# A gated cross-attention and mixture-of-experts block on one core: weights split in pieces, key sums on GpSimd, a new order in the last pair, routed weights' parts moved

**Profiler page.** The page is one execution under the profiler, slowest core; times in us unless marked ns, Lnnn a source line. Parts: engine busy times, 40 slices in busy tenths (PEclk is TensorE's granted clock), DMA queues, the critical chain, the costliest instruction groups (busy, mean ns, idle before and its releaser), DMA issues.

```text
span 515.9 us, 9237 instructions
## 1 busy us (share of the span) xinstructions
PE 484.8 (94%) x3447; PEld 347.0 (67%) x3447; DVE 347.1 (67%) x620; ACT 289.1 (56%) x419; POOL 345.4 (67%) x275
## 2 busy tenths in 40 slices
PE   1699999999999999999999999999899889999997
PEld 0566766667666666766666676666568667877885
DVE  3865668557557766666876566676876886669663
ACT  3364556555673556567355656644775654565553
POOL 4443657794598499659749965943769685946663
PEclk9999999999999999999999999999999999999999
DMA  8600000500510240060024006402704200000000
GB/s 292 162 1 1 3 1 8 75 1 1 68 16 1 30 54 1 1 80 3 3 31 53 1 1 80 143 1 38 121 0 54 29 0 22 0 22 0 1 21 22
DMA packets 19516, 18.65 MB, mean 36 GB/s; under 512 B 3224, under 2 KB 14608, under 8 KB 19472
## 3 DMA queue, kind: packets, MB, share of 16 engines
q1 hardware_dynamic: 18272, 15.95, 18.1%
q10 hardware_dynamic: 1200, 2.12, 1.1%
HBM read 8.62 MB, written 1.05 MB: 19 GB/s over the span
## 4 chain that ended last, share of the span: by engine, by line
PE 79%; issue 5%; POOL 5%; DVE 4%; DMA 3%; ACT 2%; SPq 1%; DVEq 0%; POOLq 0%; ACTq 0%
PE double L651 11%; PE bank_o L579 10%; PE double L488 8%; PE double L556 8%; PE double L516 6%; PE bank_o L572 6%; PE bank_o L672 5%; PE double L501 5%; PE double L542 5%; PE double L546 4%; PE bank_o L613 3%; PE bank_s L600 3%; POOL qk L1300 2%; PE double L527 2%; DMA r_bc<-recip 2%
## 5 line engine op out<-in xcount | busy, mean ns | idle before, releaser
L989 DVE TENSOR_REDUCE nmax<-double 128x2 fp32r<-128x768 f32 x128 | 116.6, 954 | 63.5 <-PE double L516 63.5
L810 ACT ACTIVATE probs<-double 128x1024 f32<-128x1024 f32 x96 | 96.0, 1026 | 41.3 <-PE double L556 31.1
L1251 POOL TENSOR_TENSOR psum_keys<-probs 128x1024 f32<-128x1024 f32 x30 | 71.6, 2388 | 39.0 <-ACT probs L810 22.7
L1255 POOL TENSOR_TENSOR psum_keys<-psum_keys,probs 128x1024 f32<-128x1024 f32 x30 | 71.9, 2396 | 23.9 <-ACT probs L810 21.0
L1300 POOL TENSOR_TENSOR qk<-ffn_work,qk 128x512 fp32r<-128x512 f32 x42 | 54.5, 1298 | 29.4 <-ACT qk L877 29.2
L1261 POOL TENSOR_TENSOR o_raw<-o_raw,r_bc 128x512 f32<-128x512 f32 x32 | 41.3, 1303 | 40.5 <-DMA r_bc<-recip 35.1
L579 PE MATMUL bank_o<-probs,v_sb 128*64 128x256 f32 x512 | 60.7, 379 | 0.0
L817 ACT ACTIVATE o_raw<-bank_o 128x512 f32<-128x512 f32 x32 | 19.1, 598 | 73.5 <-PE bank_o L579 73.5
L579 PEld LDWEIGHTS bank_o<-probs,v_sb 128*64 128x64 f32 x512 | 36.8, 137 | 32.1 <-issue 14.0
L556 PEld LDWEIGHTS double<-qk 64*128 64x128 f32 x768 | 54.7, 185 | 4.1
L556 PE MATMUL double<-qk 64*128 64x256 f32 x768 | 56.0, 277 | 0.0
(11 more groups left out here) (178 smaller groups left out, 882.4 us busy)
## 6 DMA issues: line engine op xcount, KB each, us to landing
r_bc<-recip SPq DMA_DIRECT2D x64, 128.0 KB, 3.8
x_tok<-in_x SPq DMA_DIRECT2D x4, 256.0 KB, 6.7
ffn_work<-in_ctx SPq DMA_DIRECT2D x4, 256.0 KB, 9.2
out<-ffn_work SPq DMA_DIRECT2D x3, 256.0 KB, 2.3
ffn_work<-in_L_ffn_w_gate SPq DMA_DIRECT2D x1, 704.0 KB, 6.0
ffn_work<-in_L_ffn_w_up SPq DMA_DIRECT2D x1, 704.0 KB, 6.4
bv_room<-in_L_ffn_w_down SPq DMA_DIRECT2D x8, 88.0 KB, 3.2
probs<-in_L_xattn_wq_w ACTq DMA_DIRECT2D x1, 512.0 KB, 4.2
```

What stands on the lines that cost most here:

```text
L810: nc.scalar.activation(probs[:, gp % PSLOT, j, :, :], double_of("S", n)[:, :, :], ACT.Exp).then_inc(att["exped"], 1)
L989: nc.vector.tensor_reduce(nmax[:, gp % 2, c:c + DK + 1:DK], double_of("M", n)[:, :, 0:T], axis=AX.X, op=ALU.max, negate=True).then_inc(att ...
L1251: nc.gpsimd.tensor_tensor(total, at[:, 0], at[:, 1], ALU.add).then_inc(att["summed1"], 1)
L1255: nc.gpsimd.tensor_tensor(total, total, at[:, 2], ALU.add).then_inc(att["summed"], 1)
```

**Old kernel.**

| what | value |
|---|---|
| time, median of 3 (lowest, highest) | 518.06 us (517.33 to 519.63) |
| the profiled execution: time, span | 518.03 us, 515.9 us |
| mean granted TensorE clock | 0.998 of full speed |
| TensorE matmul busy | 484.8 us (94%) |
| VectorE, ScalarE, GpSimd busy | 347.1, 289.1, 345.4 us |

**Reference program.**

```python
x = x + tanh(g_xattn) * attention(layernorm(x), ctx, ctx)   # 2048 tokens of 128, 16 heads of 64, 8 sequences of 256
x = x + tanh(g_ffn) * ffn(layernorm(x))

def attention(queries, keys, values):          # 256 keys of the sequence and 128 learned memory keys
    q, k, v = queries @ wq + bq, keys @ wk + bk, values @ wv + bv
    k, v = concat(k, mk), concat(v, mv)
    return softmax(q @ k.T / 8) @ v @ wo + bo

def ffn(x):                                     # 8 experts of width 176, two a token, and a shared one of 352
    scores = softmax(x @ gate_w.T); top two, normalised, times 2.5 -> combine
    routed = sum over experts of combine[e] * (silu(x @ w_gate[e]) * (x @ w_up[e])) @ w_down[e]
    return routed + (silu(x @ sw_gate) * (x @ sw_up)) @ sw_down
```

**Change tried.** The gate and up weights are loaded one group of four pairs earlier, and are split in seven pieces (SPLIT) with turns through the last eight pairs, in other room; the down weights are split in three pieces in the feed-forward stage. GpSimd adds the keys of the last two pairs too, and the last sum of keys on TensorE moves to turn 2.2 of the feed-forward stage. In the last pair, pair 30 is weighed before the shift and the third part of the transposed scores uses the third double bank and comes directly behind the second. The three parts of the routed weights, their transpose and their copy get other turns (`fF`, `fP`, `fC`), as do the leftovers of attention; the selector and the routed parts are kept in other room.

```diff
-LATE_PE = {**{("A", 3 * PAIRS - 3 + j): -0.1 + 0.02 * j for j in range(3)}, ("P", PAIRS // 2 - 1): -0.03, ("fP", 0): 1.4, ("fR", 0): 3.1, ("O", NGRP - 2): 6.3, ("L", NBLK - 2): 7.4, ("G", NBLK - 2): 9.0, ("O", NGRP - 1): 19.5,
-           ("Z", NBLK - 1): 21.0, ("L", NBLK - 1): 28.8, ("G", NBLK - 1): 30.5}
-LATE_DVE = {**{("R", RECIPS * (NGRP - 1) + k): 1.6 + 0.55 * k for k in range(RECIPS)}, ("L", NBLK - 2): 8.3,
-            **{("H", ROUTE_STEPS * (NBLK - 2) + k): 9.6 + 1.1 * k for k in range(ROUTE_STEPS)},
-            **{("H", ROUTE_STEPS * (NBLK - 1) + k): 31.1 + 0.7 * k for k in range(ROUTE_STEPS)},
-            **{("fF", k): -4.6 + 0.1 * k for k in range(SPLITS)}, ("fC", 0): 2.2}
+LATE_PE = {**{("A", 3 * PAIRS - 3 + j): -0.1 + 0.02 * j for j in range(3)}, ("P", PAIRS // 2 - 1): 2.2,
+           ("fP", 0): 2.1, ("fR", 0): 3.4, ("fP", 1): 11.0, ("fP", 2): 23.0, ("fP", 3): 40.2,
+           ("O", NGRP - 2): 10.0, ("L", NBLK - 2): 12.0, ("G", NBLK - 2): 13.5, ("O", NGRP - 1): 23.2,
+           ("Z", NBLK - 1): 24.7, ("L", NBLK - 1): 32.0, ("G", NBLK - 1): 33.5}
+LATE_DVE = {**{("R", RECIPS * (NGRP - 1) + k): 3.6 + 0.8 * k for k in range(RECIPS)}, ("L", NBLK - 2): 12.9,
+            **{("H", ROUTE_STEPS * (NBLK - 2) + k): 14.0 + 1.05 * k for k in range(ROUTE_STEPS)},
+            **{("H", ROUTE_STEPS * (NBLK - 1) + k): 34.0 + 0.65 * k for k in range(ROUTE_STEPS)},
+            **{("fF", k): 0.3 + 0.05 * k for k in range(SPLITS)}, ("fC", 0): 2.85,
+            **{("fF", SPLITS + k): 6.7 + 0.9 * k for k in range(SPLITS)}, ("fC", 1): 11.7,
+            **{("fF", 2 * SPLITS + k): 19.8 + 0.6 * k for k in range(SPLITS)}, ("fC", 2): 23.7,
+            **{("fF", 3 * SPLITS + k): 37.6 + 0.3 * k for k in range(SPLITS)}, ("fC", 3): 41.0}
...
+LAST_PE = {("A", 3 * PAIRS - 6): PAIRS - 1.38, ("A", 3 * PAIRS - 5): PAIRS - 1.36, ("A", 3 * PAIRS - 4): PAIRS - 1.2,
+           ("S", 3 * PAIRS - 1): PAIRS - 0.88, ("Z", NBLK - 2): PAIRS - 2.14}
+LAST_ACT = {("T", PAIRS - 2): PAIRS - 1.0, ("H", PAIRS - 8): PAIRS - 1.8, ("H", PAIRS - 7): PAIRS - 1.7}
+LAST_DVE = {**{("R", RECIPS * (NGRP - 2) + k): PAIRS - 3.1 + 0.04 * k + 0.3 * (k // 5) for k in range(RECIPS)},
+            ("X", NBLK - 2): PAIRS - 2.02, ("N", NBLK - 2): PAIRS - 1.2, ("G", NBLK - 2): PAIRS - 1.03}
+LAST_POOL = {("C", PAIRS - 8): PAIRS - 1.95, ("C", PAIRS - 7): PAIRS - 1.9, ("B", PAIRS - 8): PAIRS - 1.6, ("B", PAIRS - 7): PAIRS - 1.5}
...
             if kind == "S":
-                return (2 * S_DOUBLE[n % 3], 2 * S_DOUBLE[n % 3] + 1)
+                at = S_DOUBLE[n % 3] if n < 3 * PAIRS - 1 else 2
+                return (2 * at, 2 * at + 1)
...
+        SPLIT = [[(0, 0, 3)], [(0, 4, 7)], [(0, 8, 10), (0, 11, 11)], [(0, 12, 13), (1, 11, 13)], [(1, 0, 2)], [(1, 6, 8)],
+                 [(1, 3, 5), (1, 9, 10)]]
...
+        DOWN = [(NJE, NJ), (0, 6), (6, NJE)]
...
-                    if dd < PAIRS // 2 - 1:
-                        after(pe, att["summed"], 2 * dd + 1)
-                        keys = [psum_keys]
-                    else:
-                        after(pe, att["exped"], 3 * PAIRS - 1)
-                        keys = [probs[:, :, j, :, :] for j in range(3)]
+                    after(pe, att["summed"], 2 * dd + 1)
...
-                def gate_up_high(w):
-                    if w == 0:
+                def gate_up_high(k):
+                    if k == 0:
                         act.wait_ge(loads["gu_in"], 64)
-                        after(act, att["q_proj"], PAIRS - 1)
-                        after(act, att["k_proj"], PAIRS - 1)
...
+                    if k > 2:
+                        last = PAIRS - NPAIR + (4, 5, 6, 7)[k - 3]
+                        after(act, att["q_proj"], last)
+                        after(act, att["k_proj"], last)
+                    for w, lo, hi in SPLIT[k]:
+                        raw, dst = piece(w, lo, hi)
+                        ins = nc.scalar.activation(dst[0], raw, ACT.Copy)
+                    ins.then_inc(mid["gu_hi"], 1)
...
-                                  last=[(PAIRS - 1.38, "gu", 0), (PAIRS - 0.78, "gu", 1), (PAIRS - 0.02, "wd", 0), (F0 + 0.1, "sel", 0)]):
+                                  last=[(PAIRS - 7.72 + min(k, 6 - 0.3 * (k > 5)), "gu", k) for k in range(len(SPLIT))]
+                                  + [(F0 + FT * at, "wd", k) for k, at in enumerate((2.2, 4.5, 8.5))] + [(F0 + 0.1, "sel", 0)]):
...
-                                  last=[(FIRST_DVE["n", 0], "n", 0), (PAIRS - 0.75, "gu", 0), (PAIRS - 0.55, "gu", 1), (PAIRS + 0.19, "wd", 0),
-                                        (F0 + FT * (CHUNKS + 0.8), "low", 0)]):
+                                  last=[(FIRST_DVE["n", 0], "n", 0), (F0 + FT * (CHUNKS + 0.8), "low", 0)]
+                                  + [(PAIRS - 6.62 + min(k, 5.72), "gu", k) for k in range(len(SPLIT))]
+                                  + [(F0 + FT * at, "wd", k) for k, at in enumerate((2.9, 5.2, 9.3))]):
...
-                for t, n in turns(POOL_TURN, FPOOL_TURN, FIRST_POOL, LATE_POOL, own={"u": 3, "R": NBLK, "D": 2 * (PAIRS - 2), "U": CH * NBLK},
-                                  last=[(22.5, "pad", 0), (PAIRS - 1.1, "pd", 0), (PAIRS - 0.95, "pz", 0)]):
+                for t, n in turns(POOL_TURN, FPOOL_TURN, {**FIRST_POOL, **LAST_POOL}, LATE_POOL, own={"u": 3, "R": NBLK, "U": CH * NBLK},
+                                  last=[(22.5, "pad", 0), (PAIRS - 2.2, "pd", 0), (PAIRS - 1.25, "pz", 0)]):
```

More of the change, by code:

```diff
@@ new lines @@
+LATE_ACT = {("T", PAIRS - 1): 0.1, ("H", PAIRS - 6): 0.9, ("H", PAIRS - 5): 1.9,
+            ("Y", NBLK - 1): 10.5, ("L", NBLK - 2): 12.4, ("X", NBLK - 2): 14.4, ("H", PAIRS - 4): 13.2, ("H", PAIRS - 3): 14.6,
+            ("H", PAIRS - 2): 17.4, ("H", PAIRS - 1): 20.2, ("L", NBLK - 1): 32.4, ("X", NBLK - 1): 34.4}
+LATE_DVE = {**{("R", RECIPS * (NGRP - 1) + k): 3.6 + 0.8 * k for k in range(RECIPS)}, ("L", NBLK - 2): 12.9,
+            **{("H", ROUTE_STEPS * (NBLK - 2) + k): 14.0 + 1.05 * k for k in range(ROUTE_STEPS)},
+            ("Y", NBLK - 1): 23.9, ("X", NBLK - 1): 25.1, ("N", NBLK - 1): 25.5, ("G", NBLK - 1): 26.1, ("L", NBLK - 1): 33.0,
+            **{("H", ROUTE_STEPS * (NBLK - 1) + k): 34.0 + 0.65 * k for k in range(ROUTE_STEPS)},
[3 more added lines that the diff above has]
+            **{("fF", 3 * SPLITS + k): 37.6 + 0.3 * k for k in range(SPLITS)}, ("fC", 3): 41.0}
@@ new lines @@
+LATE_POOL = {("B", PAIRS - 6): 1.2, ("B", PAIRS - 5): 2.4, ("R", NBLK - 2): 0.2, **{("U", CH * (NBLK - 2) + c): 4.4 + c for c in range(CH)}, ("R", NBLK - 1): 26.6,
+             **{("U", CH * (NBLK - 1) + c): 27.2 + 1.2 * c for c in range(CH)},
+             ("C", PAIRS - 4): 11.6, ("C", PAIRS - 3): 13.0, ("B", PAIRS - 4): 14.4, ("C", PAIRS - 2): 15.8, ("B", PAIRS - 3): 17.2,
+             ("C", PAIRS - 1): 18.6, ("B", PAIRS - 2): 20.0, ("B", PAIRS - 1): 21.4}
+LAST_PE = {("A", 3 * PAIRS - 6): PAIRS - 1.38, ("A", 3 * PAIRS - 5): PAIRS - 1.36, ("A", 3 * PAIRS - 4): PAIRS - 1.2,
+           ("S", 3 * PAIRS - 1): PAIRS - 0.88, ("Z", NBLK - 2): PAIRS - 2.14}
@@ L203, in flamingo_block @@
         flat_v = v_sb[:, 0, :, :].rearrange("p c n -> p (c n)")
-        flat_k = psum_keys[:, :, :, :].rearrange("p a b c -> p (a b c)")
-        raw_sel = flat_k[:, 0:P]
+        raw_sel = y_half[:, 0:P]
         sel_sb = flat_v[:, 0:P // 2].bitcast(BF16)
         parts_blk = flat_v[:, P // 2:P // 2 + BLK // 2].bitcast(BF16)
-        cT_route = flat_k[:, P:P + BLK // 2].bitcast(BF16)
-        rest = flat_k[:, P + BLK // 2:P + BLK // 2 + CH * E]
+        cT_route = flat_p[:, 0:BLK // 2].bitcast(BF16)
+        rest = flat_p[:, BLK // 2:BLK // 2 + CH * E]
         bv_bc = bv_room[:, 0:HD]
@@ L214, in flamingo_block, with gate_up @@
         raw_gu = ffn_work[:, :].rearrange("p (w f) -> p w f", w=2)
-        gu_w = [v.rearrange("p (s f) -> p s f", s=2) for v in (cT[:, :, :].rearrange("p s t -> p (s t)")[:, 0:2 * FPAD],
-                wqk[:, :, :, :].rearrange("p w s n -> p (w s n)")[:, 0:2 * FPAD])]
+        gate_room = cT[:, :, 0:(NBLK - 1) * BLK]
+        def gate_up(w, part, c):
+            if w == 0 and c <= NJE:
+                return gate_room[:, part, c * P:(c + 1) * P]
+            which, p = (0, c - NJE - 1) if w == 0 else (0, c + 2) if c < 6 else (1, c - 3) if c < NJE else (1, c - NJE)
+            return wqk[:, which, part, p * P:(p + 1) * P]
         wd_parts = [v[:, 0:NJ * D].rearrange("p (j d) -> p j d", j=NJ) for v in (
-            mem_k[:, :, :, :].rearrange("p a b c -> p (a b c)"), wvs[:, :, :].rearrange("p s n -> p (s n)"))]
+            wvs[:, :, :].rearrange("p s n -> p (s n)"), mem_k[:, :, :, :].rearrange("p a b c -> p (a b c)"))]
         sil = ffn_work[:, 0:2 * BLK].rearrange("p (s t) -> p s t", s=2)
@@ L264, in after @@
                 eng.wait_ge(sem, (n + 1) * each)
-        pe_turn = turns(PE_TURN, FPE_TURN, FIRST_PE, LATE_PE)
+        pe_turn = turns(PE_TURN, FPE_TURN, {**FIRST_PE, **LAST_PE}, LATE_PE)
```

(109 more changed lines are left out.)

4 lines of the change are left out of this document (removed).

**Forecast.** TensorE was taken to bound the kernel; savings of 2.4, 1.7 and 3.9 us sum to 8.0 us, less 2 us coming back: 6 us faster, 512.0 us, range 509.3 to 515.8.

**Outcome.** The edit cost 1.3% of the run time.

| what | before | changed |
|---|---|---|
| time, median (lowest, highest) | 518.85 us (517.33 to 519.87) | 526.07 us (523.99 to 528.13) |
| ratio, 95% interval | | 1.0129 (1.0101 to 1.0156) |
| the profiled execution: time, span | 518.03 us, 515.9 us | 526.56 us, 524.5 us |
| mean granted TensorE clock of it | 0.998 | 0.997 |
| TensorE matmul busy | 484.8 us | 485.8 us |

What follows compares the result with a forecast made beforehand.

Steps and rivals of the forecast that it cites:

- The last pair's 2.4 us of waits go.: Last pair of heads: TensorE's idle 0.80 us for row maxima and 1.60 us for ScalarE should both go, 2.4 us.
- The last sums on GpSimd save 1.7 us, and it has the idle time.: Last sums of keys: 24 TensorE matrix passes, 2.78 us, become 8, 1.06 us; GpSimd has idle time for four more sums.
- The pieces may delay a maximum or a shift, 0 to 1 us.: Last eight pairs: the pieces there may delay a maximum or a shift, giving back another 0 to 1 us.
- the strongest way to a slower kernel: Seven pieces each delay a row maximum about 1 us, routed parts of blocks 2 and 3 come 2 us late each: 521 us.
- Routed parts ahead of the routing save 3.9 us.: First feed-forward block: TensorE's waits of 2.31 and 1.61 us go, with routed parts ahead of next block's routing: 3.9 us.
- 1 to 2 us of new waits, at the transposes: Feed-forward stage: VectorE's moved work and routing of blocks 2 and 3 closer to its parts likely bring these waits.

**Why the prediction was wrong.**

Forecast were 512.0 us, 6 us less; measured were 526.07 us against 518.85. The main cause of the slowdown is one that the prediction did not price at all: the load of the down weights was moved between two broadcasts of softmax reciprocals on SyncE's queue. With that load alone put back behind them the kernel took 520.13 us, 5.9 us less, which is level with before (ratio 1.0011, 0.9987 to 1.0036). So the load is most of the 7.2 us. Two further terms then keep the forecast gain from appearing.

- **"The last pair's 2.4 us of waits go."** True. The waits of 0.80 us for the row maxima and 1.60 us for ScalarE are in no trace of the changed order. The stretch got longer all the same, since the late broadcast put 3.31 us of new idle time into the same pair: the broadcast landed at 370.0 us, and GpSimd, ScalarE and TensorE passed the delay on in program order. The moved load has no term in the prediction, and its data are indeed read only in the feed-forward stage. But a DMA issue also costs what stands behind it in its queue: here the wait for the last values and ten issues lie between two broadcasts, and from the start of the first (356.80 us) to that of the next (365.44 us) it takes 8.6 us.
- **"The last sums on GpSimd save 1.7 us, and it has the idle time."** True: 1.07 us in place of 2.78, and with the load put back TensorE has no wait for GpSimd in the last eight pairs. That they still took 76.7 us against 77.1 before, with 2.8 us of sums and 2.4 us of waits gone from them, is due to the next term.
- **"The pieces may delay a maximum or a shift, 0 to 1 us."** The pieces are the seven parts in which the gate and up weights are split. Mis-sized: 4.5 us at the projection of values, in three waits of 1.2 to 1.9 us. I priced the pieces by amount, and it is the meeting that costs. A subtraction of 128x512 that VectorE makes in 0.68 us took 2.09 us when it started inside a GpSimd addition. The Trainium skill states the rule, under "SBUF — State Buffer", section "SBUF: two separate sides": VectorE with two SBUF inputs and a GpSimd operation that reads SBUF take one shared port pair as an exclusive lock, and the later one blocks until the first is done. The traces agree: a 32-column operation that takes 0.19 us took 2.24 us and ended 0.05 us after GpSimd's. With the load put back and three pieces moved away from the longest meetings the kernel took 516.45 us, 3.7 us less by the medians and 2.6 us by the ratios to before; with those three left out altogether 516.5 us, so the place counts more than the amount, though 1 to 2 us for the amount are not excluded. An attempt to move them by a pair in the changed kernel, without regard to the routing behind them, took 528.77 us, 2.7 us more: the routing's small operations then met GpSimd and TensorE waited 5.0 us once, in place of 4.5 us in three waits, and the granted clock fell to a mean of 0.69 around it; by the trace the loss is that lower clock, with TensorE's matmuls busy 4.6 us longer and its waits no longer in sum. So the strongest way to a slower kernel that I gave named the right place with the wrong count and price: three of seven pieces, 1.2 to 1.9 us each.
- **"Routed parts ahead of the routing save 3.9 us."** True where it stands alone, and more: the kernel before with only these turns changed took 513.7 us, 5.3 us less than before, with no wait left at the transposes. In the changed kernel it is given back in the same stage, which took 138.5 us against 134.8, and 136.4 us with the load put back. VectorE there has also the down weights' low parts and the reciprocals, which with the load put back run to 399.6 us: the output projection waits 1.63 us for the last of them, block 2's transpose 1.41, block 3's 0.53, and two feed-forward matmuls 0.94 and 0.60 us. The prediction gave 1 to 2 us of new waits, at the transposes; there they are 1.9 us, and the other three, which it did not name, are 3.2 us: 5.1 us in all. Which of the moved operations is the most costly there was not tried apart.

By the medians of the runs: the load 5.9 us, moving three pieces about 3.7 us, together 9.6 us of the 14.1 us between forecast and result; 4.5 us remain between 516.45 and 512.0 us. The traces show two things that are left, and no run takes them apart. The feed-forward stage takes 136.0 us with the three pieces moved and with them left out; 134.8 us less 3.9 us for the two waits, plus 1.1 us for the sums that moved there, would be 132.0 us (an estimate). And a wait of 2.04 us for the row maxima is still in both traces.

**What to carry to other kernels.**

An instruction moved within an in-order queue is priced by what stands behind it, not by what it itself must be ready for: look up who waits for the next entry. Work of VectorE on SBUF alone is priced by whether GpSimd is running at that time; a slot between two short operations is only free if it stays so when everything after it moves by 1 us. When several moves land on one engine, run the cheapest one alone first: here it was worth more (5.3 us) than the whole.

**What the runs showed of the hardware that was not expected.**

**Size does not matter in a meeting with GpSimd.** Two 128x32 operations of VectorE, 0.26 us together, took 2.29 us, and a single one 2.35 us instead of 0.19: the length of a GpSimd addition of 128x1024 (2.36 us), whatever the columns. So what counts is how long GpSimd's operation still runs. The row maxima, which read PSUM, took their 0.91 us each through such additions.

**A wait of 2 us may or may not cost clock as well.** Busy time by stretch (length, then PE, PEld, DVE, ACT, POOL, granted clock, DMA), first the kernel with the three low parts in pairs 26 and 30, then the one with them left out; both hold the same wait of 2.04 us:

```profile
340.00:350.00 10.00, 7.96 (x44) 6.39 (x40) 7.19 (x9) 2.31 (x3) 4.69 (x3) 0.83 0.00 0
```

```profile
340.00:350.00 10.00, 7.96 (x60) 6.38 (x58) 8.38 (x12) 3.61 (x5) 4.31 (x3) 1.00 0.00 1
```

The mean of 0.83 says that TensorE spent part of the stretch at the lower of its two levels (1.2 in place of 2.4 GHz). With three low parts one pair later and the load left between the broadcasts, it fell at the wait of 5.0 us, and again, to a mean of 0.73, at one of 3.75 us; the first of the two:

```profile
340.00:350.00 10.00, 5.03 (x32) 4.49 (x33) 7.79 (x11) 1.68 (x3) 4.95 (x3) 0.69 0.00 0
```

In the kernel with the parts in pairs 26 and 30, six of ten executions had a mean clock of 0.999 or 1.000 and took 515.38 to 516.72 us, and three had 0.989 and took 521.04 to 521.48 us: about 5 us of spread in one kernel, which is as much as any single term here and is why its interval is wide. Only one of the slow ones was traced, so whether the others held the same waits is not shown.
